# Layer 0 of a recurrent mixture-of-experts network: experts on sorted blocks of 256 rows, and the scan as a recurrence

## The chip, the cores and the metric

The program runs on one core of a Trainium2 chip. The metric is the device time of one execution in microseconds. The kernel before took 2905.15 us, the median of 3 runs (2904.44 to 2905.6).

The engines are TensorE (PE; its weight loads are shown apart as PEld), VectorE (DVE), ScalarE (ACT), GpSimd (POOL) and SyncE (SP), which only issues DMAs and waits here. Each runs its own list of instructions in order, and semaphores tie the lists together.

## The reference

The network has four layers. Each adds `mixer(xn) * silu(experts(xn))` or something like it to the stream `x`. Only layer 0 is touched. There `xn = layernorm(x)` with x of 2 sequences x 1024 tokens x 128 features (2048 tokens), and

```
# the scan (n = 16 states, A = -exp(A_log)); B, C: 16 columns each of xn @ W_x; delta = softplus(...)
dA_cumsum = exp(reverse cumsum of delta * A over the later tokens)      # of token t: all tokens after t
xs = cumsum(delta * u * B * dA_cumsum) / (dA_cumsum + 1e-12)
y  = sum over n of xs * C + u * D;   mixer = y @ W_out + b_out
# the experts: 8 of them, each token goes to its best 2, each with weight 0.5
h = gelu(x @ W1[e] + b1[e]);  h = gelu(h @ W2[e] + b2[e]);  out = h @ W3[e] + b3[e]   # 128 -> 512 -> 512 -> 128
x = x + mixer(xn) * silu(0.5 * (out of first + out of second expert))
```

All is float32.

## The kernel before

Activations lie transposed in SBUF: 128 features on the partitions, 2048 tokens along a "slot" (18 slots of 128 x 2048 float32). A chunk is 512 tokens. The work is cut into stages (`Stage`), each a block of instruction lists for all engines, with a barrier between two stages. No planner is used: the order on each engine is the order in which the Python loops issue.

`layer0` runs these stages: the first two experts' weights are fetched; layer norm; `router` (scores of 8 experts, the best two, their weights 0.5 turned so that experts lie on partitions, as bf16); `cast_selectors`; `spread_rows`, which spreads each expert's weight row over 128 partitions with selector matmuls; `scan_inputs` (delta, B and C); then `experts_and_scan`, the loop that this document is about; the output projection (`project`), and `merge` (silu, product, sum).

`experts_and_scan` computes every expert on every token and multiplies by the weight, which is 0 for most. It has 32 steps, one for each expert and chunk, and beside it the scan's 32 steps, one for each state and sequence (1024 tokens). In its iteration i, TensorE issues `spread_row` of B for scan step i-2 (two bf16 matmuls that copy a row over 128 partitions into banks 6 and 7), `first(i)` (4 matmuls of 512 columns), `second(i-1)` (16), `spread_row` of C, into the same two banks, and `third(i-2)` (4). The hidden groups of `first` and `second` go round banks 0 to 3, and ScalarE takes each with a GELU (L664). Between the second and third GELU of `second`, ScalarE does `decays`: it loads another function table, computes exponential (L682), logarithm (L687) and again an exponential (L689), that is dA_cumsum and the inverse of dA_cumsum + 1e-12, and loads the GELU table back. VectorE does for a scan step: product of du with B's banks (L714), product with the decay (L717), a running sum (`tensor_tensor_scan`, L719), product with C's banks (L723), and for an expert step it gates the result (L732) and adds it to the accumulator (L736). GpSimd multiplies the scan step by the inverse (L771) and adds it to y (L773). SyncE fetches an expert's 1.5 MB when the expert before it in the same half of the weight buffer is done.

Other lines that the rows name: L459 is an instruction of the router on 128 x 128 elements, L546 the sum in `merge`, L1040 and L1093 are ScalarE copies or activations of other layers, L1206 matmuls of 128 columns in layer 2, L1006 a DMA issue in layer 1.

Of the kernel before, what the change touches and what calls it, by code (L numbers as in the profile page):

```python
# [18 lines left out]
U32 = mybir.dt.uint32  # L19
AX = mybir.AxisListType  # L20
# [15 lines left out]
class Layout:  # L36
# [29 lines left out]
    ("iota", 128, 16), ("even", 128, 1), ("odd", 128, 1), ("eps_1e5", 128, 1), ("eps_scan", 128, 1),  # L66
    ("eps_wkv", 128, 1), ("start", 128, 16), ("zero", 128, 1),
# [62 lines left out]
class Arrivals:  # L130


    def __init__(self, nc, ctx):
# [4 lines left out]
        self.experts = [sems("experts0_loaded", 2), sems("experts1_loaded", 1), sems("experts2_loaded", 1),  # L138
# [177 lines left out]
def scan_inputs(kit, xn, low, delta, suffix, rows):  # L316

    nc = kit.nc
    with Stage(kit, "scan_in") as st:
        proj, low_ready, bc_ready, z_ready, z_copied = map(st.sem, ("proj", "low", "bc", "z", "z_copied"))  # L320
        neg_abs, exped, logged, own, a_exp = map(st.sem, ("neg_abs", "exped", "logged", "own", "a_exp"))
        block = st.block()
        bc = kit.slot(rows)[0:32, :]
# [12 lines left out]
        def _(act):  # L336
# [8 lines left out]
            for c in range(NC):  # L345
                act.wait_ge(neg_abs, c + 1)
                nc.scalar.activation(kit.chunk(suffix, c), kit.chunk(suffix, c), ACT.Exp).then_inc(exped, 1)
                act.wait_ge(exped, c + 1)
                nc.scalar.activation(kit.chunk(suffix, c), kit.chunk(suffix, c), ACT.Ln, bias=kit.c("ones")[:, 0:1]).then_inc(logged, 1)

        @block.vector
        def _(dve):
# [4 lines left out]
            nc.vector.tensor_scalar(kit.scratch[:, 16:32], kit.scratch[:, 0:NSTATE], -1.0, None, ALU.mult)  # L357
            for c in range(NC):
# [3 lines left out]
            for c in range(NC):  # L362
                dve.wait_ge(logged, c + 1)
                nc.vector.scalar_tensor_tensor(kit.chunk(delta, c), kit.chunk(delta, c), 0.0, kit.chunk(suffix, c),
                                               ALU.max, ALU.add).then_inc(own, 1)

# [126 lines left out]

def spread_rows(kit, name, stacked, matrices, outs):
# [59 lines left out]
E0_COLS = HID + HB * HID + HB * P  # L554
N_EXP0 = 8


def experts_and_scan(kit, dram, landed, xn, weights, acc, h1, h2, delta, rows, stacked, rest, du, suffix, y, halves):

    nc = kit.nc
    steps = [(e, c) for e in range(N_EXP0) for c in range(NC)]
    n_steps = len(steps)
    assert n_steps == NSTATE * BATCH
    w1 = [kit.experts[:, b * E0_COLS:b * E0_COLS + HID] for b in range(2)]
    w2 = [kit.experts[:, b * E0_COLS + HID:b * E0_COLS + HID + HB * HID].rearrange("p (k n) -> p k n", n=HID) for b in range(2)]  # L570
# [1335 lines left out]
```

## Time and profile before

| | |
|---|---|
| median of the runs | 2905.15 us |
| span of the profiled execution | 2905.5 us |
| TensorE busy, share of the span | 2558.6 us, 88% |
| VectorE | 1709.0 us, 59% |
| ScalarE | 1230.4 us, 42% |
| GpSimd | 282.6 us, 10% |
| mean granted TensorE clock | 0.889 of full speed |
| bytes moved by DMA | 53.50 MB |

The profile is of one execution. Busy times are sums over an engine's instructions; several engines are busy at the same time, so they don't add up to the span. The granted clock is 1.0 at 2.4 GHz and 0.5 at 1.2 GHz; means lie between. A float32 matmul appears as two MATMUL records (two passes over its columns); each record's duration includes the way through the array, so passes follow one another more closely than their durations say. "Idle before" is the time in which the engine stood before an instruction, with what released it; PEq is TensorE's sequencer, which mostly means a barrier between stages.

### The profile page before, as it was taken

To read this page: it belongs to the slowest core of one execution; us is meant where nothing else is said; L and a number is where in the kernel's file an instruction comes from. 1 tells how busy PE (TensorE), PEld (TensorE's weight loads), DVE (VectorE), ACT (ScalarE), POOL (GpSimd) and SP (SyncE) were. 2 spreads that over 40 slices of the span, in tenths; PEclk is the share of its full clock that TensorE was granted. 3 is DMA by queue.
4 is the path that set the end of the run, shared out by engine and by line. 5 is a ranking of instruction groups with operands and counts; after the bars stand their busy time and mean duration, and the time that the engine had idled before them with its cause. 6 is when DMAs were issued, how large, how long until landed. Compare 5 with 4: busy or idle time off the path is not lost. (4 is left out here: it accounts for less than half of the span.)

```text
span 2905.5 us, 30420 instructions
## 1 busy us (share of the span) xinstructions
PE 2558.6 (88%) x11560; PEld 1070.6 (37%) x11560; DVE 1709.0 (59%) x2356; ACT 1230.4 (42%) x1427; POOL 282.6 (10%) x350
## 2 busy tenths in 40 slices
PE   6899999999859999977997898766669999967997
PEld 3344444444322333323444634235512333223443
DVE  3324444344459888844554644598668888834333
ACT  2555555455423666662222222200214666652333
POOL 0012212112210000000000000041020000000000
PEclk6899999999977999996998978865668999986999
DMA  3000000000012222101000000000012222110000
GB/s 117 0 22 0 22 22 22 22 22 0 0 15 28 30 30 32 24 12 44 0 0 25 1 1 0 0 0 1 1 22 26 29 33 30 21 51 0 15 0 15
DMA packets 24673, 53.50 MB, mean 18 GB/s; under 512 B 11376, under 2 KB 11376, under 8 KB 22768
## 3 DMA queue, kind: packets, MB, share of 16 engines
q1 hardware_dynamic: 24384, 51.21, 9.4%
q8 instruction: 92, 1.51, 0.2%
q14 instruction: 53, 0.43, 0.0%
q10 hardware_dynamic: 144, 0.35, 0.0%
HBM read 27.03 MB, written 1.05 MB: 10 GB/s over the span
## 5 line engine op out<-in xcount | busy, mean ns | idle before, releaser
L977 DVE TENSOR_REDUCE scratch<-psum 128x1 f32<-128x512 f32 x1024 | 683.3, 691 | 93.9 <-PE psum L916 83.6
L1040 ACT ACTIVATE slots<-psum 128x1024 f32<-128x1024 f32 x512 | 523.8, 1024 | 339.4 <-PE psum L928 334.5
L603 PE MATMUL psum<-slots,experts 128*128 128x512 f32 x1280 | 560.1, 597 | 11.4 <-PEq L115 6.9
L916 PE MATMUL psum<-slots 96*128 96x512 bf16 x1024 | 426.5, 418 | 45.6 <-DMA slots<-experts 30.6
L603 PEld LDWEIGHTS psum<-slots,experts 128*128 128x128 f32 x1280 | 244.9, 192 | 311.3 <-issue 301.4
L895 PE MATMUL psum<-slots 128*32 128x256 f32 x4096 | 325.9, 391 | 1.8 <-ACT slots L1040 1.7
L664 ACT ACTIVATE slots<-psum,small_sb 128x512 f32<-128x512 f32 x256 | 172.2, 686 | 323.6 <-PE psum L603 323.2
L928 PE MATMUL psum<-slots 99*128 99x512 bf16 x1024 | 309.0, 383 | 0.0
L916 PEld LDWEIGHTS psum<-slots 96*128 96x128 bf16 x1024 | 99.1, 97 | 353.8 <-DVE scratch L977 237.5
L717 DVE TENSOR_TENSOR slots<-slots 128x1024 f32<-128x1024 f32 x32 | 39.2, 1225 | 306.9 <-ACT slots L682 306.9
L895 PEld LDWEIGHTS psum<-slots 128*32 128x32 f32 x4096 | 81.2, 108 | 218.8 <-issue 201.1
L1653 DVE TENSOR_TENSOR slots<-slots 128x2048 f32<-128x2048 f32 x32 | 73.3, 2292 | 150.1 <-ACT slots L1645 150.1
L1645 ACT ACTIVATE slots<-psum,small_sb 128x512 f32<-128x512 f32 x128 | 87.9, 687 | 136.1 <-PE psum L1627 136.1
L1093 ACT ACTIVATE slots<-psum 128x512 f32<-128x512 f32 x100 | 59.7, 597 | 196.8 <-PE psum L1076 196.8
L1101 DVE TENSOR_TENSOR slots<-slots,psum 128x512 f32<-128x512 f32 x100 | 68.8, 688 | 123.3 <-ACT slots L1093 123.3
L771 POOL TENSOR_TENSOR slots<-slots 128x1024 f32<-128x1024 f32 x32 | 75.0, 2343 | 612.9 <-DVE slots L723 612.9
L288 PE MATMUL psum<-slots,small_sb 128*128 128x512 f32 x112 | 64.9, 741 | 71.1 <-PEq L115 71.1
L928 PEld LDWEIGHTS psum<-slots 99*128 99x128 bf16 x1024 | 95.8, 99 | 83.3 <-issue 32.0
L1627 PE MATMUL psum<-slots,experts 128*128 128x512 f32 x256 | 116.9, 601 | 2.6 <-PEq L115 2.6
L627 PE MATMUL psum<-slots,experts 128*128 128x512 f32 x256 | 116.8, 599 | 0.0
L1634 PE MATMUL psum<-slots,experts 128*128 128x512 f32 x256 | 115.3, 594 | 0.0
L1075 PE MATMUL psum<-slots,experts 128*128 128x512 f32 x200 | 105.4, 609 | 5.3 <-PEq L115 5.3
(247 smaller groups left out, 2775.9 us busy)
## 6 DMA issues: line engine op xcount, KB each, us to landing
slots<-experts SPq DMA_DIRECT2D x384, 48.0 KB
experts<-experts_in SPq DMA_DIRECT2D x8, 1536.0 KB, 6.6
slots<-scratch SPq DMA_DIRECT2D x256, 1.5 KB
slots<-slots SPq DMA_DIRECT2D x128, 32.0 KB
experts<-experts_in SPq DMA_DIRECT2D x8, 512.0 KB, 5.0
experts<-experts_in SPq DMA_DIRECT2D x1, 3072.0 KB, 9.7
small_sb<-small_in SPq DMA_DIRECT2D x1, 1927.0 KB, 10.5
slots<-sel_in SPq DMA_DIRECT2D x1, 1920.0 KB, 18.8
```

What stands on the lines that cost most here:

```text
L603: last = nc.tensor.matmul(kit.bank(g % 4), lhs, rhs, start=n == 0, stop=n == len(operands) - 1)
L627: last = nc.tensor.matmul(kit.bank(4 + i % 2), w3[e % 2][:, k, :], kit.chunk(h2[i % 2], k), start=k == 0, stop=k == HB - 1)
L664: nc.scalar.activation(out, kit.bank(g % 4), ACT.Gelu, bias=bias).then_inc(gelu_done, 1)
L895: last = nc.tensor.matmul(kit.bank(6 + c)[32 * j:32 * j + 32, at:at + CH // 2], v[:, KT * b + t, h // 2 * 2:h // 2 * 2 + 2, :], probs[:, ( ...
L916: nc.tensor.matmul(kit.bank(c), qs[0:PAIR_ROWS, r, t * P:(t + 1) * P], ks[0:PAIR_ROWS, r, c * CH:(c + 1) * CH], start=True, stop=True).the ...
L928: last = nc.tensor.matmul(banks_b[u % 2][:, c * CH:(c + 1) * CH], ks[0:FULL_ROWS, r, t * P:(t + 1) * P], qs[0:FULL_ROWS, r, c * CH:(c + 1) ...
L977: nc.vector.tensor_reduce(half_max[:, i % 2, t, c:c + 1], kit.bank(c), AX.X, ALU.max, negate=True).then_inc(maxed, 1)
L1040: nc.scalar.activation(probs[:, u % RING, :], banks_b[u % 2], ACT.Exp, scale=scale).then_inc(exped, 1)
L1075: nc.tensor.matmul(kit.bank(2 * (i % 2)), weight(gate(m)), kit.chunk(xn, c), start=True, stop=True)
L1627: nc.tensor.matmul(kit.bank(m), w1(e, m), kit.chunk(xn, c), start=True, stop=True).then_inc(hidden, 1)
L1634: last = nc.tensor.matmul(kit.bank(4 + c), w2(e, k), kit.chunk(hidden_slots[(i - 1) % 2], k), start=False, stop=e == n_exp - 1 and k == HB ...
L1645: nc.scalar.activation(kit.chunk(hidden_slots[i % 2], m), kit.bank(m), ACT.Relu, bias=kit.w("f_b1")[:, HB * e + m:HB * e + m + 1]).then_in ...
```

## The change

The loop's experts run on rows sorted by expert. What is new, in the order of the program:

- `start_rows` fills a table in DRAM with 5888 empty rows of 129 words (3 MB) and brings a code for each of 2 x 2048 token choices into SBUF; `await_rows` waits for the codes. The prefetch of two experts' weights is gone.
- `sort_tokens` takes the place of `router` and `spread_rows`: scores, best two, and then for each token and choice the place in an order sorted by expert, where each expert's rows begin at a multiple of 256 (ranks by a matmul with a strictly triangular matrix and running sums). It also turns the tokens so that a token is a row, and computes for each of the 23 blocks which expert it belongs to.
- `scan_inputs` also issues 32 indirect DMAs on GpSimd (`indirect_dma_start`), each of which scatters 128 token rows to their places in DRAM, and does what the loop's head did before: splitting B and C in bf16 parts, the reverse running sum, du and y.
- `experts_and_scan` runs 23 blocks of 256 rows. SyncE reads a block's expert from SBUF into a register, and fetches that expert's weights (three pieces, 1.64 MB in all, with the biases) and the block's rows. TensorE turns the rows back, and runs the three layers on 256 columns; the third has the hidden units as its stationary operand, so that rows come out as rows. Hidden groups go round three banks, B and C have two banks each. GpSimd scatters the results to DRAM with two indirect DMAs a block.
- The scan is a recurrence: `scan = decay * scan + w`, with decay = exp(delta * A) of the token itself, in the one scan instruction. The factor dA_cumsum / (dA_cumsum + 1e-12) is a share, 0.5 * (1 + tanh(...)), computed on ScalarE; the 0.5 goes into du. Scan step k stands at half 3k/2 of the loop (rounded down; an iteration has two halves), so four steps fall on three blocks.
- `combine` fetches both results of each token, adds and turns them on TensorE, and applies silu(0.5 * ...) on ScalarE; `gate_residual` has only the product and the sum. The expert buffer has 6416 columns instead of 6144.

The core of the diff:

```diff
+BLOCKS0 = (TOP0 * TOK + 8 * (ROWS0 - 1)) // ROWS0
+TAGGED = P + 1
+X_RING = 5
+        @block.gpsimd                                  # in scan_inputs
+        def _(pool):
+            pool.wait_ge(arrivals.filled, 16)
+            for j in range(NT):
+                for k in range(TOP0):
+                    nc.gpsimd.indirect_dma_start(slots_dram, bass.IndirectOffsetOnAxis(ap=places[:, k, j:j + 1], axis=0),
+                                                 sorted_rows[:, k, j, :], None).then_inc(arrivals.scattered, 16)
...
+    def scan_steps(i, half):
+        return [k for k in range(n_steps) if 3 * k // 2 == 2 * i + half]
+            def fetch(n, b):                           # SyncE
+                e = sp.value_load(block_experts[:, b:b + 1], min_val=0, max_val=N_EXP0 - 1)
+                piece = dram[bass.ds(e, 1), :, starts[n]:starts[n] + PIECES0[n]].rearrange("a p n -> p (a n)")
+                sp.dma_start(ring[n][b % 2], piece).then_inc(landed[n][b % 2], 16)
+            for b in range(2):
+                fetch(0, b)
+            sp.wait_ge(arrivals.scattered, 16 * TOP0 * NT)
+            for b in range(2):
+                fetch_rows(b)
...
+            def third(b):                              # TensorE
+                w = ring[2][b % 2]
+                pe.wait_ge(landed[2][b % 2], 16 * (b // 2 + 1))
+                pe.wait_ge(gelu_done, min(8 * (b + 1) + 4, 8 * n_blocks))
+                pe.wait_ge(x_ready, min(b + 4, n_blocks))
+                if b >= 1:
+                    pe.wait_ge(taken, b)
+                for h in range(2):
+                    for k in range(HB):
+                        last = nc.tensor.matmul(kit.bank(3)[:, h * P:(h + 1) * P], second_hidden[b % 2][:, k, h * P:(h + 1) * P],
+                                                w[:, k * P:(k + 1) * P], start=k == 0, stop=k == HB - 1)
+                last.then_inc(expert_out, 1)
+            def spread_step(k):
+                for banks, row, free, done in ((4, k // 2, b_used, b_spread), (6, NSTATE + k // 2, c_used, c_spread)):
+                    if k >= 1:
+                        pe.wait_ge(free, k)
+                    for c in range(2):
+                        at = k % 2 * SEQ + c * CH
+                        last = nc.tensor.matmul(kit.bank(banks + c), kit.sel[0:96, row, :], parts[:, at:at + CH], start=True, stop=True)
+                    last.then_inc(done, 1)
+            turn_rows(0)
+            for i in range(n_blocks + 2):
+                for k in scan_steps(i, 0):
+                    spread_step(k)
+                if i < n_blocks:
+                    first(i)
                 for m in range(HB):
+                    if 1 <= i <= n_blocks:
+                        second(i - 1, m)
+                    if m == 1 and i + 1 < n_blocks:
+                        turn_rows(i + 1)
+                for k in scan_steps(i, 1):
+                    spread_step(k)
                 if i >= 2:
                     third(i - 2)
...
+            def decays(steps):                         # ScalarE
+                for k in steps:
+                    if k >= 3:
+                        act.wait_ge(shared, k - 2)
+                    if k == steps[0]:
+                        nc.scalar.preload_act_table_set("exp_and_others")
+                    of = slice(k % 2 * SEQ, (k % 2 + 1) * SEQ)
+                    nc.scalar.activation(decay[k % 3], kit.slot(delta)[:, of], ACT.Exp,
+                                         scale=a_neg[:, k // 2:k // 2 + 1]).then_inc(decay_ready, 1)
+                    nc.scalar.activation(share[k % 3], kit.slot(suffix)[:, of], ACT.Tanh, bias=kit.c("half_log_eps"),
+                                         scale=a_half[:, k // 2:k // 2 + 1]).then_inc(share_ready, 1)
+                for m in range(HB):
+                    if 1 <= i <= n_blocks:
+                        w = ring[1][(i - 1) % 2]
+                        gelu(second_hidden[(i - 1) % 2][:, m], w[:, HB * HID + m:HB * HID + m + 1])
+                    if m == 1 and i > 0 and steps:
+                        decays(steps)
+            def scan_step(k):                          # VectorE
...
+                nc.vector.tensor_tensor(w, kit.slot(du)[:, at:at + SEQ], b_banks, ALU.mult).then_inc(b_used, 1)
+                nc.vector.tensor_tensor_scan(scan, decay[k % 3], w, 0.0, ALU.mult, ALU.add).then_inc(scanned, 1)
+                nc.vector.scalar_tensor_tensor(w, share[k % 3], 1.0, scan, ALU.add, ALU.mult).then_inc(shared, 1)
+                nc.vector.tensor_tensor(w, w, c_banks, ALU.mult).then_inc(c_used, 1)
+            take_rows(0)
+            for i in range(n_blocks + 2):
+                for k in scan_steps(i, 0):
+                    scan_step(k)
+                if i + 1 < n_blocks:
+                    take_rows(i + 1)
+                for k in scan_steps(i, 1):
+                    scan_step(k)
                 if i >= 2:
+                    take_result(i - 2)
```

`turn_rows(b)` is two transposes of a block's rows into bank 3, `take_rows(b)` VectorE's copy of them to SBUF, `take_result(b)` its addition of the third bias on the way from bank 3. On GpSimd an iteration has `add_step(k)`, y += w (1024 columns), for its steps, and then `give_back(i - 2)`, the two indirect DMAs.

## Rows read from the trace of the kernel before

**Rows 1.** Busy time by stage: stretch, its length, each engine's busy us (instructions), clock, DMA share, GB/s
```profile
28.70:48.80 20.10, 10.13 (x48) 9.50 (x48) 9.04 (x56) 1.02 (x1) 1.38 (x1) 0.51 0.00 0
48.80:67.80 19.00, 14.56 (x32) 3.77 (x32) 9.17 (x4) 7.51 (x4) 0.00 (x0) 0.50 0.00 1
67.80:88.40 20.60, 13.65 (x24) 3.89 (x25) 8.33 (x13) 11.59 (x19) 0.00 (x0) 0.75 0.00 0
88.40:796.30 707.90, 694.69 (x1665) 306.54 (x1665) 292.31 (x198) 367.54 (x422) 150.46 (x64) 0.99 0.04 14
...
803.20:811.20 8.00, 0.02 (x1) 0.06 (x1) 5.27 (x8) 3.47 (x5) 0.00 (x0) 0.77 0.00 0
811.20:2905.50 2094.30, 1804.37 (x9736) 736.32 (x9736) 1375.38 (x2065) 832.49 (x968) 130.52 (x281) 0.87 0.11 17
```

**Rows 2.** Timeline of TensorE, three stretches of the loop: start, us, instruction, count, idle before
```profile
102.94 16.38 PE L603 MATMUL psum<-slots,experts 128*128 128x512 f32 x32 [4.58 <-ACT slots L664]
...
399.58 16.47 PE L603 MATMUL psum<-slots,experts 128*128 128x512 f32 x38
...
416.33 3.60 PE L627 MATMUL psum<-slots,experts 128*128 128x512 f32 x8
419.76 0.60 PE L634 MATMUL psum<-slots,sel_sb 96*128 96x512 bf16 x2
420.20 17.33 PE L603 MATMUL psum<-slots,experts 128*128 128x512 f32 x40
...
786.00 0.60 PE L634 MATMUL psum<-slots,sel_sb 96*128 96x512 bf16 x2 [4.05 <-DVE slots L714]
786.44 5.29 PE L627 MATMUL psum<-slots,experts 128*128 128x512 f32 x8
```

**Rows 3.** Groups of the loop by form, 88 to 796 us: count, busy us, mean ns, idle before
```profile
L664 ACT ACTIVATE slots<-psum,small_sb 128x512 f32<-128x512 f32 x256 | 172.2, 686 | 323.6 <-PE psum L603 323.2
...
L773 POOL TENSOR_TENSOR slots<-slots 128x1024 f32<-128x1024 f32 x32 | 75.5, 2359 | 2.5
L771 POOL TENSOR_TENSOR slots<-slots 128x1024 f32<-128x1024 f32 x32 | 75.0, 2343 | 612.9 <-DVE slots L723 612.9
L719 DVE TENSOR_TENSOR_SCAN slots<-consts_sb,slots 128x1024 f32<-128x1024 f32 x32 | 73.3, 2291 | 1.1
L736 DVE TENSOR_TENSOR slots<-slots,scratch 128x512 f32<-128x512 f32 x28 | 67.8, 2422 | 1.0
...
L664 ACT ACT_TABLE_LOAD x32 | 41.1, 1283 | 1.5 <-PEq L115 1.0
...
L717 DVE TENSOR_TENSOR slots<-slots 128x1024 f32<-128x1024 f32 x32 | 39.2, 1225 | 306.9 <-ACT slots L682 306.9
...
L682 ACT ACTIVATE slots<-slots,scratch 128x1024 f32<-128x1024 f32 x32 | 36.7, 1148 | 0.4
L689 ACT ACTIVATE slots<-slots 128x1024 f32<-128x1024 f32 x32 | 33.8, 1056 | 1.0
```

**Rows 4.** Timeline of TensorE in layer 2: matmuls of 128 columns, two passes each
```profile
1603.56 1.95 PE L1206 MATMUL psum<-slots 128*128 128x128 f32 x16
```

**Rows 5.** Groups of the whole span, on ScalarE, without a bias from SBUF
```profile
L1040 ACT ACTIVATE slots<-psum 128x1024 f32<-128x1024 f32 x512 | 523.8, 1024 | 339.4 <-PE psum L928 334.5
...
L1093 ACT ACTIVATE slots<-psum 128x512 f32<-128x512 f32 x100 | 59.7, 597 | 196.8 <-PE psum L1076 196.8
```

**Rows 6.** DMA issues (KB, us to landing), and one issue in SyncE's timeline
```profile
experts<-experts_in SPq DMA_DIRECT2D x8, 1536.0 KB, 6.6
...
879.79 0.67 SPq L1006 DMA_DIRECT2D slots<-experts  x1
```

**Rows 7.** Timeline of the router: a vector instruction on 128 x 128 elements
```profile
39.39 0.29 DVE L459 TENSOR_TENSOR slots<-consts_sb,slots 128x128 f32<-128x128 f32 x1
```

**Rows 8.** Groups of the merge, 803 to 811 us, where GpSimd is idle
```profile
L546 DVE TENSOR_TENSOR slots<-slots 128x512 f32<-128x512 f32 x4 | 2.8, 692 | 0.1
```

More of the change, by code:

```diff
@@ L725, in gate @@
-            def gate(i):
-                e, c = steps[i]
-                dve.wait_ge(expert_out, i + 1)
-                out = kit.chunk(acc, c) if e == 0 else gated
-                if i > NC:
-                    dve.wait_ge(own, i - NC)
-                nc.vector.scalar_tensor_tensor(out, kit.bank(4 + i % 2), kit.w("e_b3")[:, e:e + 1],
-                                               weights[e][:, c * CH:(c + 1) * CH], ALU.add, ALU.mult).then_inc(taken, 1)
-                if e > 0:
-                    dve.wait_ge(taken, i + 1)
-                    nc.vector.tensor_tensor(kit.chunk(acc, c), kit.chunk(acc, c), gated, ALU.add).then_inc(own, 1)
@@ new lines, in combine, with _ @@
+def combine(kit, name, results_dram, top, scale, func, rows_at, dst):
+    nc = kit.nc
+    rows = flat_slots(kit, rows_at, top).rearrange("p (k j n) -> p k j n", k=top, n=P)
+    per = NT // NC
+    with Stage(kit, name) as st:
+        loaded = [st.sem(f"loaded{c}") for c in range(NC)]
+        summed = st.sem("summed")
+        block = st.block()
+        @block.sync
+        def _(sp):
+            for c in range(NC):
+                for k in range(top):
+                    from_rows = results_dram[k * TOK + c * CH:k * TOK + (c + 1) * CH].rearrange("(j p) n -> p j n", p=P)
+                    sp.dma_start(rows[:, k, c * per:(c + 1) * per, :], from_rows).then_inc(loaded[c], 16)
+        @block.tensor
+        def _(pe):
+            for c in range(NC):
+                pe.wait_ge(loaded[c], 16 * top)
+                for j in range(per):
+                    for k in range(top):
+                        last = nc.tensor.matmul(kit.bank(c)[:, j * P:(j + 1) * P], rows[:, k, c * per + j, :], kit.c("ident"),
+                                                start=k == 0, stop=k == top - 1)
+                last.then_inc(summed, 1)
+        @block.scalar
+        def _(act):
+            for c in range(NC):
+                act.wait_ge(summed, c + 1)
+                nc.scalar.activation(kit.chunk(dst, c), kit.bank(c), func, scale=scale)
@@ new lines, in gate_residual, with _ @@
+def gate_residual(kit, name, x, s, g):
+    nc = kit.nc
+    with Stage(kit, name) as st:
+        gated = st.sem("gated")
+        block = st.block()
+        @block.vector
+        def _(dve):
+            for c in range(NC):
+                nc.vector.tensor_tensor(kit.chunk(s, c), kit.chunk(s, c), kit.chunk(g, c), ALU.mult).then_inc(gated, 1)
+            for c in range(NC):
+                dve.wait_ge(gated, c + 1)
+                nc.vector.tensor_tensor(kit.chunk(x, c), kit.chunk(x, c), kit.chunk(s, c), ALU.add)
@@ L1680, in layer0 @@
     await_small(kit, arrivals)
-    weights = [kit.slot(3 + e // 2).bitcast(BF16)[:, e % 2 * TOK:(e % 2 + 1) * TOK] for e in range(N_EXP0)]
-    router(kit, "r0", XN, "tokens", None, 8, "half", rows=None, stacked=8, work=9, tmp=10)
+    await_rows(kit, arrivals)
+    sort_tokens(kit, "r0", XN, "tokens", TOP0, ROWS0, BLOCKS0, work=3, tokens=tokens, places=places, block_experts=block_experts)
     cast_selectors(kit, arrivals, SEL_SLOT)
-    spread_rows(kit, "sp0", 8, range(8), weights)
-    scan_inputs(kit, XN, low=14, delta=10, suffix=11, rows=15)
```

464 lines of the change are left out of this document (297 added, 167 removed), and 1 row of the table SMALL.

## The prediction

> **What bounds the kernel now.** I read the stage windows first [rows 1]. Layer 0 ends at 811.2 us; the other 2094.3 us belong to layers that the change doesn't touch. Its largest part by far is the loop that holds experts and scan, 707.9 us, in which TensorE is busy 694.7 at a granted clock of 0.99. The timeline of TensorE [rows 2] shows no pause in a step: 38 passes of L603 follow one another in 16.47 us. A float32 matmul of 512 columns is two passes, each (16.47 - 0.17)/38 = 0.43 us. A step has 4 + 16 + 4 such matmuls (20.6 us) and four bf16 spreads (0.88; two stand between 419.76 and 420.20), 21.5 us; 32 steps give 687. The groups of the loop [rows 3] show the others waiting: ScalarE stands 323.6 us before L664, VectorE 306.9 before L717 (ended by the decay, L682), GpSimd 612.9 before L771. So TensorE alone bounds the loop, and each matmul removed shortens it until another chain ends last. One execution is used throughout: its span, 2905.5 us, is 0.35 above the median of the runs, 2905.15, so nothing is added for what lies around it.
>
> **The expert loop: the work.** All 8 experts on 2048 columns (16,384 columns) become 23 blocks of 256 rows (5888). The figures:
> - First layer F: 4 matmuls of 256 columns, half of 0.86 each, 1.72 us. Second layer: 16, 6.87 us. Turning rows: 2 passes of 128 columns, and the third layer T: 8 matmuls, 16 passes, at (1.95 - 0.17)/16 = 0.11 a pass [rows 4]: 0.22 and 1.78. A block is 10.6 us.
> - A scan step's spreads S stay at 0.88 us.
> - The GELU of 256 columns: 512 cost 0.686 and 512 more columns 0.427 (1.024 - 0.597) [rows 3, 5], so 0.686 - 0.213 = 0.47.
> - Decay and share on ScalarE: the exponential with a scale from SBUF 1.15; the tanh has a second such operand, and one costs 0.09 (1.148 against 1.056), so 1.24; two table loads of 1.28 around each burst as before [rows 3]. Logarithm and second exponential go.
> - VectorE: product with B 1.22, scan 2.29, product with (1 + share) 1.23, product with C 1.22: 5.96 us in a chain, 6.05 with its hand-overs [rows 3]. The scan now reads two streams from SBUF; I price it as L719. GpSimd keeps one addition of 2.36.
>
> Four steps fall on three blocks: TensorE 3 x 10.6 + 4 x 0.88 = 35.3 us, VectorE 24.2 and six small copies of some 0.4, ScalarE 24 x 0.47 + 4 x 2.39 + 6 x 1.28 = 28.5. TensorE would still be the bound, but its program order makes it wait. ScalarE's program has a block's decays behind the second GELU of the second layer **of the same iteration**, while the step that needs them stands at its head on TensorE and VectorE.
>
> **The loop, one period of three iterations**, from the head of the first (it has steps a and b, the second c at its end, the third d at its head):
> - S(a) to 0.88, F to 2.6, second layer and turning to 9.7. Its second group ends at 6.0 and its GELU at 6.7, so the table is there at 8.0, decay a at 9.15, share 10.35, b's pair 12.75, table 14.0. VectorE: scan of a 9.15 to 11.45, products to 13.95. S(b)'s second half needs that bank: TensorE stands from 10.1 to 14.0 (**3.9**). T to 16.3. Step b on VectorE: its scan waits for the addition on GpSimd (to 16.35), ends its chain at 21.15.
> - Second iteration: F to 18.0, second layer to 25.1, S(c) at once. Decays of c at 23.4 to 25.75. Chain c ends 31.7.
> - T to 27.8, then S(d) wants C's bank: 28.2 to 31.7 (**3.5**). F to 33.9, second layer to 41.0; decay d is ready at 40.45, chain d ends 45.2. Only behind it VectorE copies the next block's rows, and T waits for that copy: 41.0 to 45.65 (**4.65**).
>
> 12.05 us of pauses make the period 47.4. Behind pauses of this size the granted clock has dropped: after 4.58 us of waiting 32 passes took 16.38 where 32 x 0.43 + 0.17 = 13.9 would do (2.5 lost), after 4.05 us 8 passes took 5.29 against 3.60 (1.7 lost) [rows 2]. I take 2.3 us for six pauses in ten, 4.2 a period (none to all: 0 to 7): 51.5 or so. Eight periods are 412. The first iteration has no second layer and its decays come first (-8.8), the first T's and the last F lack (-3.5), the last block's result, its return to memory and the wait for it add 8: **408 us**, a change of -300 (ends: -334 without any clock loss, -270 with all of it and 2 us of lock conflicts a period). Weights: 23 x 1.64 MB, a block each 17 us; 1536 KB landed in 6.6 us [rows 6], so they hide if SyncE's reading of the expert's number takes under some 3 us; if not, the block waits for them.
>
> **What stands before the loop.**
> - Sorting replaces the router. Same logits, maxima and indices; then a chain of some 20 vector instructions and three small matmuls in place of 16 turned tiles and their copy. Instructions of this kind take up to 0.29 us [rows 7]. +2 us. The token codes are 4096 elements of 4 bytes behind a fill of 3 MB on one queue, and a barrier now waits for them: +4 (0 to 12).
> - Spreading the weights goes: -19.0, a stage of its own [rows 1].
> - The scan's inputs took 20.6 us [rows 1]. VectorE's part grows by 2 scans, 2 subtractions, du, y and 2 more subtractions, 13.1 us (they ran under the loop's first matmuls before). Beside it GpSimd issues 32 indirect DMAs, which no row shows. Below stands a plain issue on SyncE, 0.67 us; above, GpSimd's 2.36 us for 1024 columns [rows 3, 6]. I take 1.4, nearer the middle: 32 x 1.4 + 2 = 46.8, so GpSimd ends this stage, +26 (ends: +13, when VectorE ends it, and +57).
> - The Trainium skill (SBUF — State Buffer, "SBUF: two separate sides") says that GpSimd can't write a DMA's descriptors while VectorE holds the shared port. The trace has the lock the other way round: L736 takes 2.42 us beside L773, and the same form 0.69 (L546) without it [rows 3, 8]. By that rule GpSimd would stand for the 13.1 us and for the eight older instructions of 0.69, 19 us, and the kernel would take 2659; the sum doesn't take it.
> - The first block's rows must be scattered, fetched, turned and copied before F: +6.
>
> **Behind the loop.** Combine is new: 8 DMAs (a first wait of 2.5 us), then 64 passes of 128 columns at 0.11, or at 0.22 at half clock; TensorE comes cold, so 11; the last Silu, barrier: +17 (10 to 25). W_out stays. The gate loses its Silu and table load: 8 additions and products of 0.69 and a start, -1.5.
>
> **Sum** of the changes: 6 - 19 + 26 + 6 - 300 + 17 - 1.5 = -265.5; 2905.5 - 265.5 = **2640 us**. All ends low and high give some 2550 and 2730.
>
> **Rivals.**
> - *The pauses vanish*: the chains run a block behind and TensorE alone bounds. 8 x 35.3 = 282 for the loop, 2514. For it: the busy sums. Against: the order above leaves no room.
> - *TensorE stays at half clock.* For: in the spreading stage it was busy 14.56 of 19.0 us at a clock of 0.50 all through [rows 1]. Against: here 8.6 us stand without a pause, and after 4.58 us of waiting it recovered. A period would be 2 x 35.3 + 3, the loop 586, the kernel about 2820.
> - *Indirect DMAs cost 2.4 to 4 us each*: 2670 to 2725.
> - **Slower**: *the indirect DMA's price decides.* GpSimd builds 128 destinations one by one. At T us each the first stage grows by 32 x (T - 1.4), and the loop's period becomes GpSimd's 6T + 9.4 once that passes 51.5 (T = 7). Gain and loss meet at T = 8.1; at 8.5 it is 227 + 72 us over my sum, 2939. For: it is work per row. Against: 64 ns a row is far above anything GpSimd shows (2.3 ns a column).
>
> **Chances.** Forecast (2585 to 2670) 0.62; indirect DMAs dearer 0.18; half clock 0.09; no pauses 0.08; slower 0.03. The range of 8 in 10 leaves out most of the two outer cases: 2570 to 2735. A difference under 0.2% (6 us) is what a measurement of this kernel can't tell; no case lies there. Faster 0.97, same 0.00, slower 0.03.
>
> **What would show it.** In the profile after: 23 x 8 GELUs of 0.47 us; a loop of about 408 us with three pauses of TensorE in each 51 us, ended by L714's successor (C's bank) twice and by the row copy once; scans of 2.29 us; the decay as releaser of the scan; GpSimd's issue as the end of the scan-input stage. It is wrong if TensorE's idle share in the loop is under 15%, if the loop's clock is under 0.7, if the sort and scan-input stages together exceed 90 us, or if SyncE's weight DMAs appear as releasers of TensorE.

## The result, and the profile after

The changed kernel takes 2651.44 us (2645.92 to 2652.35, 4 runs) where the kernel before took 2905.38 on the same chip: a ratio of 0.9122, 95% interval 0.9109 to 0.9135. The forecast was 2640, range 2570 to 2735. The profiled execution has a span of 2643.9 us, 261.6 less than the profile before; the sum had -265.5. It is the fastest of the four: by the medians the change is -253.9 us, 11.4 short of the sum.

The stages of the kernel after, in the columns of [rows 1]: sorting; the scan's inputs with the scattering of rows; the first block's rows; the loop; the combination; the output product; the gate; the other layers.

```profile
30.20:51.90 21.70, 11.34 (x54) 10.70 (x55) 12.75 (x74) 4.04 (x9) 0.00 (x0) 0.59 0.00 1
51.90:102.50 50.60, 13.73 (x24) 3.87 (x24) 20.92 (x24) 17.56 (x24) 37.56 (x32) 0.60 0.13 42
102.50:108.80 6.30, 0.48 (x2) 0.42 (x3) 0.00 (x0) 6.19 (x6) 0.00 (x0) 0.50 0.62 153
108.80:532.20 423.40, 320.84 (x1461) 262.51 (x1459) 212.33 (x174) 209.99 (x291) 120.05 (x78) 0.87 0.33 102
532.20:545.80 13.60, 8.87 (x64) 8.68 (x65) 0.00 (x0) 3.67 (x5) 0.00 (x0) 0.75 0.55 154
545.80:550.60 4.80, 3.67 (x8) 1.43 (x8) 1.50 (x2) 1.38 (x2) 0.00 (x0) 1.00 0.00 0
550.60:555.80 5.20, 0.00 (x0) 0.01 (x1) 4.90 (x8) 0.00 (x0) 0.00 (x0) 0.71 0.00 0
555.80:2643.90 2088.10, 1793.79 (x9736) 734.22 (x9736) 1374.97 (x2065) 832.95 (x968) 130.98 (x281) 0.87 0.11 17
```

Against [rows 1]: the scan's inputs start at 51.9 instead of 67.8 (-15.9), take 50.6 instead of 20.6 (+30.0), then come 6.3 for the first rows, a loop of 423.4 instead of 707.9 (-284.5) and 13.6 for the combination. The loop's clock fell from 0.99 to 0.87 and TensorE's busy share from 98% to 76%: what was a loop without a gap now has them. Its timeline shows which, over one period of three iterations (start, us, instruction, count, idle before and its releaser):

```profile
309.50 3.75 PE L827 MATMUL psum<-experts,slots 128*128 128x128 f32 x16 [4.78 <-DVE slots L917]
313.05 1.42 PE L837 MATMUL psum<-slots,sel_sb 96*128 96x512 bf16 x4
314.31 5.38 PE L791 MATMUL psum<-slots,experts 128*128 128x256 f32 x24
...
327.61 1.04 PE L837 MATMUL psum<-slots,sel_sb 96*128 96x512 bf16 x2 [3.82 <-DVE slots L913]
328.44 3.13 PE L827 MATMUL psum<-experts,slots 128*128 128x128 f32 x16
...
341.15 1.95 PE L827 MATMUL psum<-experts,slots 128*128 128x128 f32 x16
...
347.04 0.60 PE L837 MATMUL psum<-slots,sel_sb 96*128 96x512 bf16 x2 [3.50 <-DVE slots L913]
347.48 7.03 PE L791 MATMUL psum<-slots,experts 128*128 128x256 f32 x24
```

L827 is the third layer, L837 a spread, L791 the first and second layers; x24 are 24 passes, two to a matmul. There are three pauses, of 4.78, 3.82 and 3.50 us (forecast 4.65, 3.9, 3.5), the first ended by the row copy (L917), the other two by the product with C (L913), as foreseen. What stands behind each pause is slow: the third layer takes 3.75 or 3.13 us there and 1.95 where nothing waited, 24 passes of the first two layers 7.03 instead of 5.38. The pattern repeats from 148.31 to 470.00, six periods in 321.7 us: 53.6 each, 51.5 forecast.

The groups of the loop by form, which answer to [rows 3] (count, busy us, mean ns, idle before):

```profile
L863 ACT ACTIVATE slots<-psum,experts 128x256 f32<-128x256 f32 x184 | 82.5, 473 | 199.4 <-PE psum L791 199.0
L907 DVE TENSOR_TENSOR_SCAN slots<-slots 128x1024 f32<-128x1024 f32 x32 | 79.8, 2492 | 124.3 <-issue 68.7 <-ACT slots L874 55.0
L945 POOL TENSOR_TENSOR slots<-slots 128x1024 f32<-128x1024 f32 x32 | 75.3, 2352 | 280.5 <-DVE slots L913 280.5
...
L951 POOL DMA_INDIRECT results<-scratch,slots x46 | 44.8, 973 | 28.1 <-DVE scratch L924 18.5 <-issue 7.5 <-POOL slots L945 1.9
...
L910 DVE SCALAR_TENSOR_TENSOR slots<-slots 128x1024 f32<-128x1024 f32 x32 | 39.2, 1225 | 1.1
...
L876 ACT ACTIVATE slots<-slots,consts_sb,scratch 128x1024 f32<-128x1024 f32 x31 | 38.0, 1226 | 0.0
```

The GELU of 256 columns takes 0.473 us (0.47 forecast), 184 of them; the tanh 1.23 (1.24); the new product 1.225 (1.23). The scan takes 2.49 on average (2.29 forecast); "What the runs showed of the hardware" has the reason. ScalarE and VectorE are busy half of the loop, GpSimd 28%, TensorE 76%: no engine is full.

### The profile page after: what moved, and what is told of

Same layout as the page of the kernel before. It is cut to its first block and busy times, and to the rows that moved or that the text cites. A ratio compares the mean times of both kernels' runs of the same rounds, so it can differ in the third digit from the quotient of the medians.

```text
span 2643.9 us, 30512 instructions
## 1 busy us (share of the span) xinstructions
PE 2168.4 (82%) x11396; PEld 1030.3 (39%) x11396; DVE 1635.4 (62%) x2357; ACT 1081.1 (41%) x1310; POOL 288.8 (11%) x395
## 2 busy tenths in 40 slices
DMA packets 50611, 92.14 MB, mean 35 GB/s; under 512 B 18224, under 2 KB 28208, under 8 KB 46736
## 5 line engine op out<-in xcount | busy, mean ns | idle before, releaser
L1275 ACT ACTIVATE slots<-psum 128x1024 f32<-128x1024 f32 x512 | 524.2, 1024 | 338.8 <-PE psum L1163 334.0
L791 PE MATMUL psum<-slots,experts 128*128 128x256 f32 x920 | 218.8, 395 | 0.0
L791 PEld LDWEIGHTS psum<-slots,experts 128*128 128x128 f32 x920 | 180.3, 201 | 31.9 <-issue 5.0
L863 ACT ACTIVATE slots<-psum,experts 128x256 f32<-128x256 f32 x184 | 82.5, 473 | 199.4 <-PE psum L791 199.0
L907 DVE TENSOR_TENSOR_SCAN slots<-slots 128x1024 f32<-128x1024 f32 x32 | 79.8, 2492 | 124.3 <-issue 68.7
L1880 ACT ACTIVATE slots<-psum,small_sb 128x512 f32<-128x512 f32 x128 | 88.0, 687 | 136.1 <-PE psum L1862 136.1
L1862 PE MATMUL psum<-slots,experts 128*128 128x512 f32 x256 | 116.9, 601 | 2.6 <-PEq L116 2.6
L1869 PE MATMUL psum<-slots,experts 128*128 128x512 f32 x256 | 115.3, 594 | 0.0
L1310 PE MATMUL psum<-slots,experts 128*128 128x512 f32 x200 | 105.6, 610 | 5.3 <-PEq L116 5.3
L1311 PE MATMUL psum<-slots,experts 128*128 128x512 f32 x200 | 103.9, 601 | 0.0
```

The lines of the kernel that those rows point to most:

```text
L791: last = nc.tensor.matmul(kit.bank(g % HIDDEN)[:, 0:ROWS0], lhs, rhs, start=n == 0, stop=n == len(operands) - 1)
L863: nc.scalar.activation(out, kit.bank(g % HIDDEN)[:, 0:ROWS0], ACT.Gelu, bias=bias).then_inc(gelu_done, 1)
L1275: nc.scalar.activation(probs[:, u % RING, :], banks_b[u % 2], ACT.Exp, scale=scale).then_inc(exped, 1)
L1310: nc.tensor.matmul(kit.bank(2 * (i % 2)), weight(gate(m)), kit.chunk(xn, c), start=True, stop=True)
L1311: nc.tensor.matmul(kit.bank(2 * (i % 2) + 1), weight(up(m)), kit.chunk(xn, c), start=True, stop=True).then_inc(product, 1)
L1862: nc.tensor.matmul(kit.bank(m), w1(e, m), kit.chunk(xn, c), start=True, stop=True).then_inc(hidden, 1)
```

## The experiments

A gain "against the changed kernel" is the difference of two ratios times 2905 us, so that different chips can be compared; the changed kernel's ratio is 0.9122. The layers that no edit touches took between 2088.1 and 2097.0 us in the profiles of these kernels, so a difference of a few us between two totals says nothing; where it matters, the start of the combination is given (536.03 us in the changed kernel), which lies ahead of them. The expectations number the pauses in the order in which a period has them: first 3.82, second 3.50, third 4.78.

**e1: the decays one iteration earlier.** In the changed kernel ScalarE computes a block's decays behind the second GELU of the iteration that needs them at its head.

```
-                steps = scan_steps(i, 0) + scan_steps(i, 1)
                 if i == 0:
-                    decays(steps)
+                    decays(scan_steps(0, 0) + scan_steps(0, 1))
+                steps = scan_steps(i + 1, 0) + scan_steps(i + 1, 1)
...
-                    if m == 1 and i > 0 and steps:
+                    if m == 1 and steps:
                         decays(steps)
```

> The decays and shares of an iteration's scan steps are issued one iteration earlier on ScalarE; nothing else moves. Theory (TensorE's program order waits for chains that wait for late decays): the first and third pause of a period (3.82 and 4.78 us) go, with the clock that each costs (2.1 us), the second (3.5 us, C's banks between neighbouring steps) stays; ScalarE's double burst now holds the hidden banks for 2 us once a period. Period 53.6 -> 43, kernel 85 us faster than the changed kernel, about 2566. Rival (the clock loss has another cause than the pauses): 8 x (8.6 - 2) = 53 us faster only, 2598. Rival (VectorE's chains, not the decays, set the pauses): no change.

Measured: 2571.2 us (2566.59 to 2576.02), ratio 0.8858 (0.8842 to 0.8875), 77 us against the changed kernel. The combination starts at 453.72, 82.3 us earlier. TensorE's timeline:

```profile
276.41 5.05 PE L791 MATMUL psum<-slots,experts 128*128 128x256 f32 x22 [1.36 <-ACT slots L863]
...
303.26 1.03 PE L837 MATMUL psum<-slots,sel_sb 96*128 96x512 bf16 x2 [3.50 <-DVE slots L913]
304.09 6.39 PE L791 MATMUL psum<-slots,experts 128*128 128x256 f32 x24
...
318.60 5.05 PE L791 MATMUL psum<-slots,experts 128*128 128x256 f32 x22 [1.36 <-ACT slots L863]
```

The pauses of 4.78 and 3.82 us are gone and one of 1.36 is new: ScalarE's burst for two steps holds back a GELU. The period is 42.1 us (43 expected). So two of the three pauses hung on when the decays were computed, not on how long any instruction took.

**e2: the head step's C spread behind the second layer's first group.** The pause of 3.50 us is TensorE waiting at the head of an iteration for VectorE to finish with C's bank.

```
                 for k in scan_steps(i, 0):
-                    spread_step(k)
+                    spread_step(k, "b")
...
                         second(i - 1, m)
+                    if m == 0:
+                        for k in scan_steps(i, 0):
+                            spread_step(k, "c")
```

> The spread of C of a step at the head of an iteration is issued behind the second layer's first group instead of at once; nothing else moves. Theory: only the second pause (3.5 us) goes, with its clock (2.1 us): 8 x 5.6 = 45 us faster, about 2606. Rival (clock not tied to the pauses): 28 us, 2623. Rival (the pause only moves, since step d's chain then ends later and T waits longer for the row copy behind it): under 10 us.

Measured: 2610.45 us (2603.14 to 2613.14), ratio 0.898 (0.896 to 0.8999), 41 us gained. The pause of 3.50 is gone, the others stand:

```profile
290.99 3.46 PE L827 MATMUL psum<-experts,slots 128*128 128x128 f32 x16 [4.79 <-DVE slots L921]
...
308.65 1.03 PE L838 MATMUL psum<-slots,sel_sb 96*128 96x512 bf16 x2 [3.82 <-DVE slots L917]
```

**e3: both edits together.**

> Both edits: decays one iteration ahead and the late spread of C. Theory: no pause is left but the 2 us behind ScalarE's double burst; TensorE's 35.3 us a period and little else: period 37.5, loop about 297 us instead of 423, kernel about 2525, granted clock of the loop 0.97 or more. Rival (another chain is close behind: VectorE with GpSimd's lock, 27 to 32 us a period, or the weight DMAs, 1.64 MB in 12 us): period 41 or more, above 2555.

Measured: 2532.93 us (2529.41 to 2538.03), ratio 0.8726 (0.8708 to 0.8745), 115 us gained; 77 and 41 make 118. The gains add up, since each edit takes away its own pauses. What is left:

```profile
254.59 2.02 PE L827 MATMUL psum<-experts,slots 128*128 128x128 f32 x16 [1.67 <-DVE slots L921]
...
292.29 2.02 PE L827 MATMUL psum<-experts,slots 128*128 128x128 f32 x16 [1.62 <-DVE slots L921]
```

A period is 37.7 us, and behind a pause of this size the third layer takes 2.02 us, not 3.75. The loop ran at full clock: 1.00 between 145 and 400 us. The combination starts at 420.25, 115.8 us earlier than in the changed kernel.

**e4: the pauses kept, filled with useless matmuls.** This prices the clock by itself: 7, 7 and 10 matmuls whose result nobody reads stand ahead of the three waits.

```
+            def keep_busy(n):
...
+                for _ in range(n):
+                    nc.tensor.matmul(kit.bank(group[0] % HIDDEN)[:, 0:ROWS0], kit.c("ident"), kit.slot(xn)[:, 0:ROWS0], start=True, stop=True)
...
+                    if banks == 6 and k % 2 == 1 and k > 1:
+                        keep_busy(7)
...
+                if i % 3 == 2 and i < n_blocks:
+                    keep_busy(10)
```

> The changed kernel with useless matmuls of 256 columns issued in each of the three pauses (7, 7 and 10 of 0.43 us, all shorter than the pause), their result overwritten. Theory (each pause costs its length and 2.1 us of half clock behind it): the waits stay where they are, the clock of the loop rises from 0.87 to 0.97 or more, the period falls from 53.6 to 47.4: 8 x 6.2 = 50 us faster, about 2601. Rival (the missing time is not clock but lock conflicts and hand-overs): same as the changed kernel within 6 us, or slower.

Measured: 2615.03 us (2612.78 to 2616.95), ratio 0.9001 (0.8986 to 0.9016), 35 us gained with more work. The three places, the third layer's first and once more a period later:

```profile
244.66 2.02 PE L827 MATMUL psum<-experts,slots 128*128 128x128 f32 x16 [0.47 <-DVE slots L927]
...
260.68 0.61 PE L845 MATMUL psum<-slots,sel_sb 96*128 96x512 bf16 x2 [0.79 <-DVE slots L923]
...
278.71 0.60 PE L845 MATMUL psum<-slots,sel_sb 96*128 96x512 bf16 x2 [0.48 <-DVE slots L923]
...
292.99 2.02 PE L827 MATMUL psum<-experts,slots 128*128 128x128 f32 x16 [0.47 <-DVE slots L927]
```

The period is 292.99 - 244.66 = 48.3 instead of 53.6, and the granted clock of the loop's middle (148 to 486 us) is 1.00 instead of 0.88 (148 to 470). The waits keep their length, filled or not: from the last 16 passes of the second layer to the third layer 8.41 us here and 8.40 in the changed kernel, from the last spread to the one that waits for the product with C 4.40 (4.41) and, a pause later, 4.10 (4.10). So 5.3 us a period, 1.8 a pause on average, are what half clock behind the pauses cost. The expectation of 2601 was 14 us too good: it took 8 periods at 6.2 us, and the runs have 5.3 us in the 7.2 periods between the first third layer and the combination, which starts 36.9 us earlier.

**s1: the scan's new form alone, in the kernel before.** The recurrence and the tanh share replace logarithm and quotient; the experts stay as they were.

```
-                nc.vector.tensor_tensor(work, work, decay, ALU.mult).then_inc(decayed, 1)
+                nc.vector.tensor_tensor_scan(scan, decay, work, 0.0, ALU.mult, ALU.add).then_inc(decayed, 1)
...
-                nc.gpsimd.tensor_tensor(tmp, work, inv, ALU.mult).then_inc(weighted, 1)
-                pool.wait_ge(weighted, i + 1)
```

> The kernel before with one part of the change alone: its scan as a recurrence, with a share from one tanh; the experts stay whole. Theory: in that kernel TensorE alone bounds the loop (694.7 us busy of 707.9) and ScalarE, VectorE and GpSimd stand waiting for it, so shorter chains on them buy nothing but a few us of the tail behind the last matmul: 2897 to 2905 us, within 0.3% of before. Rival: the scan's new form carries a part of the gain by itself, 20 us or more (then TensorE did wait for chains in the kernel before, and the profile would show pauses that go).

Measured: 2904.16 us (2901.42 to 2905.83, 11 runs) beside 2905.84, ratio 1.0 (0.9991 to 1.0009). The row for the window of the fourth of [rows 1]:

```profile
88.40:796.30 707.90, 697.02 (x1669) 307.55 (x1670) 245.80 (x199) 337.07 (x391) 74.99 (x32) 0.99 0.04 14
```

GpSimd's work is halved (150.46 to 74.99), VectorE has 46 us less, ScalarE 30. The window is that of before; in this run the output projection's first matmul stands at 791.99 instead of 796.30, so the loop is 4.3 us shorter. Nearly all of it lies in the tail: TensorE's pause before the last spread is 2.27 us instead of 4.05 (the last but one line of [rows 2]), and the last 8 passes take 3.60 instead of 5.29. Up to 781 us the two kernels are 0.3 us apart, since TensorE is busy throughout. Half of the change, put into the kernel before, is worth these few us of tail, which the totals can't tell from nothing.

**s2: the blocks with the old scan.** The other half undone: the lines of the old scan (exponential, logarithm, exponential; running sum; GpSimd's product) put back into the changed kernel.

> The changed kernel with the other part undone: sorted blocks, but the scan by exponential, logarithm, quotient and running sum again. Theory: the three pauses of TensorE in a period hang on when the decays are computed and on VectorE's chain, and that chain is no shorter in the old form (product, product, running sum, product with C: some 6 us); ScalarE's burst grows by about one exponential of 1.06 us a step and GpSimd gets one product of 2.36 back, both beside TensorE's work. So the loop changes by a few us only: about 2655, 2645 to 2670. Rival: ScalarE's longer burst stands on the path at every decay (step b's decays behind step a's) and the loop gets more than 60 us longer, 2710 and more: then the scan's new form is what makes the blocks pay.

Measured: 2664.03 us (2663.41 to 2664.93), ratio 0.9172 (0.9158 to 0.9186): 15 us slower than the changed kernel.

```profile
355.89 0.60 PE L838 MATMUL psum<-slots,sel_sb 96*128 96x512 bf16 x2 [3.50 <-DVE slots L918]
...
371.84 3.75 PE L828 MATMUL psum<-experts,slots 128*128 128x128 f32 x16 [4.80 <-DVE slots L922]
...
390.50 0.65 PE L838 MATMUL psum<-slots,sel_sb 96*128 96x512 bf16 x2 [3.83 <-DVE slots L918]
```

The same three pauses at the same length; the period is 54.7 (152.80 to 481.09, six of them). Of the 12.8 us by which its combination starts later (548.80 against 536.03), 4.5 are there at the first third layer (152.80 against 148.31), 6.6 come in those six periods, and 1.7 behind them. Of the 4.5, 1.4 stand already at the loop's first matmul (109.70 against 108.32); s3, whose scan is the new one, has such a delay too (its first scattering DMA at 54.21 against 52.63), so the old scan isn't needed for it. The other 3.1 are one pause, 6.41 us where the changed kernel has 4.23, behind a scan of 4.31 us that runs beside GpSimd's second instruction of the step, and 24 passes at 7.95 instead of 7.03 behind the pause. So the blocks carry nearly all of the gain, and the scan's new form some 6% of it.

**s3: half of the scattering DMAs.** The rows of the second choice are not placed and the combination reads the first choice's results twice.

```
-                for k in range(TOP0):
+                for k in range(1):
```

> The changed kernel with 16 of its 32 scattering DMAs: the rows of each token's second choice are not placed, and the combination reads the first choice's results twice; the loop still works on 23 blocks. Theory: the stage of the scan's inputs ends with GpSimd, which issues one such DMA each 1.26 us from 52.6 us on; with 16 of them it would be through at about 74, and VectorE's own work of 20.9 us and its hand-overs end the stage, near 85: 15 us less, 2636 us. Rival: the stage is set by VectorE or by the arrival of the rows, and nothing goes: 2648 to 2653.

Measured: 2632.5 us (2628.75 to 2641.21), ratio 0.906 (0.9045 to 0.9075), 18 us gained. The stage and the arrival of the first rows, against 50.60 + 6.30 before the edit, and the loop's first matmul, here and then in the changed kernel:

```profile
51.90:92.20 40.30, 13.70 (x24) 3.88 (x24) 22.22 (x25) 23.19 (x29) 18.05 (x16) 0.63 0.17 49
```

```profile
92.29 0.69 PE L801 MATMUL psum<-consts_sb,slots 128*128 128x128 f32 x2 [25.09 <-DMA slots<-slots]
```

```profile
108.32 0.69 PE L801 MATMUL psum<-consts_sb,slots 128*128 128x128 f32 x2 [42.67 <-DMA slots<-slots]
```

The first matmul of the loop starts 16.0 us earlier, though the scattering began 1.6 later (54.21 against 52.63). In the changed kernel VectorE's last instruction of the stage ends at 84.8 and GpSimd's last DMA at 99.6: GpSimd's issue ends the stage. With 16 DMAs it is through at 76.8, and VectorE ends the stage at 86.3, as the theory had it.

**e5: e3, and the row copy first.** The last pause of e3 is ended by the row copy, which VectorE has behind a scan step in every third iteration.

```
+                copy_first = i % 3 == 2
+                if copy_first and i + 1 < n_blocks:
+                    take_rows(i + 1)
                 for k in scan_steps(i, 0):
                     scan_step(k)
-                if i + 1 < n_blocks:
+                if not copy_first and i + 1 < n_blocks:
```

> Both moves (decays one iteration earlier, the head step's second C spread behind the next block's first group), and in each third iteration VectorE copies the next block's rows before its scan step and not behind it. Theory: the one pause that is left in the kernel with both moves, 1.67 us of TensorE before the third layer, ended by that copy, goes with the clock loss behind it: 1.6 us off a period of 37.75, about 13 us: 2520 (2512 to 2526). Rival: VectorE's chain of two scan steps beside GpSimd's additions is itself late, and the pause only moves from the row copy to the product with C: no change from 2533.

Measured: 2536.29 us (2528.78 to 2538.62), ratio 0.873 (0.8713 to 0.8746): the same as e3. The pause moved, and neither to the copy nor to the product with C:

```profile
216.49 0.59 PE L791 MATMUL psum<-slots,experts 128*128 128x256 f32 x2
...
218.88 3.32 PE L791 MATMUL psum<-slots,experts 128*128 128x256 f32 x14 [1.79 <-ACT slots L867]
```

ScalarE's timeline beside it:

```profile
210.80 0.47 ACT L867 ACTIVATE slots<-psum,experts 128x256 f32<-128x256 f32 x1 [1.87 <-PE psum L791]
211.29 1.28 ACT L876 ACT_TABLE_LOAD   x1
...
217.06 1.28 ACT L867 ACT_TABLE_LOAD   x1
```

TensorE has run out of hidden banks behind the burst of two steps' decays, 7.06 us from 211.29 to 218.35. Two chains had been late by nearly the same amount. My theory fell; the rival had the result and the wrong engine.

**e6 and e7: a burst for each step.** e6 is e5 with four single bursts a period instead of one double and two single ones; e7 is e6 with the row copy last.

```
+            bursts = [{4: 1, 8: 2}, {6: 3}, {6: 0}]
...
+                if burst.get(4, n_steps) < n_steps:
+                    decays([burst[4]])
...
-                    if m == 1 and steps:
-                        decays(steps)
+                    if burst.get(5 + m, n_steps) < n_steps:
+                        decays([burst[5 + m]])
```

> The kernel with both moves and the row copy first, whose last pause (1.79 us, TensorE waits for a GELU) stands behind ScalarE's burst of two steps' decays: 2 table loads and 4 instructions, 7.06 us between two GELUs. Here each step's decays are a burst of their own (4.9 us), four in a period instead of three, set where each step needs them. Theory: with the third hidden bank a burst of 4.9 us is hidden, as the single bursts of that kernel are; ScalarE has 2.57 us more to do in a period of 36, 31 us in all; the period falls from 37.75 to 36.0, 8 times 1.7 = 14 us less: 2522 (2515 to 2530). Rival: step b's decays, now computed behind the first layer's GELUs of its own iteration, come too late for its chain or hold up the second layer's GELUs, and TensorE waits there instead: 2535 or more.

> The same single bursts, with the row copy behind the scan step in every iteration again. Theory: VectorE's chain of two steps is spread out by the later decays of step b, but the copy stands again behind the head step's chain, and the wait of 1.67 us before the third layer comes back in each period: 2535, 10 to 15 us over the version with the copy first. Rival: with step c's decays no longer early, the chains no longer crowd and the copy is in time: the same as the version with the copy first, within 4 us.

Measured: e6 2550.68 us (2546.73 to 2552.8), ratio 0.8779 (0.8767 to 0.8791), 14 us worse than e5 where 14 us better were expected; e7 2564.0 (2560.07 to 2565.63), ratio 0.882 (0.8808 to 0.8832), 13 us over e6 as expected. In e6:

```profile
237.11 1.46 PE L791 MATMUL psum<-slots,experts 128*128 128x256 f32 x6
240.57 5.84 PE L791 MATMUL psum<-slots,experts 128*128 128x256 f32 x18 [2.00 <-ACT slots L867]
```

The burst behind which it waits is a single one, of 4.9 us, but it stands behind the last GELU of an iteration (235.15 to 240.04). There TensorE has only spreads, the third layer and the first groups ahead of it; behind the second GELU of the second layer, where the single bursts of e5 stand, it has two more groups as well. The clock takes its part too: in three of the seven periods the 18 passes behind this pause take 5.84 us, as here, at a granted clock of 0.70, and in the others they run at full clock (4.15 us). The rival named a wait on ScalarE, but at step b's burst; it came at step c's. And the row copy, worth nothing in e5 against e3, is worth 13 us between e7 and e6, which ran on one chip: in e7 both pauses stand, 1.63 to 1.64 (L924, the copy) and 2.0 (L867), at different places of the period. The best version is e3, and e5 with it.

## Why the prediction was right

By its own steps:

- **TensorE bounds the loop of before.** Shown by s1: shorter chains on three engines change nothing up to the tail.
- **The front, -13 forecast, -15.9 measured; the rows +6, +6.3 measured.** The spreading stage's 19.0 went, sorting is 1.6 us longer than the router was, and it starts 1.5 later; the barrier behind codes and fill cost less than the 4 us allowed.
- **The scan's inputs, +26 forecast, +30.0 measured.** The bound was named rightly (s3). An indirect DMA has a price of 0.96 us and 0.30 of idle, 1.26 where I took 1.4; 32 of them would be 40.3. They took 47.0, from 52.63 to 99.64, and then 2.9 to the end of the stage. The 7 us between are DMAs that took longer than 0.96 us beside instructions of VectorE; the sum took no such lock. GpSimd's timeline, then VectorE's:

```profile
71.18 0.96 POOL L338 DMA_INDIRECT slots<-slots,scratch  x1 [0.31 <-issue]
72.44 2.84 POOL L338 DMA_INDIRECT slots<-slots,scratch  x1 [0.30 <-issue]
75.59 1.90 POOL L338 DMA_INDIRECT slots<-slots,scratch  x1 [0.30 <-issue]
77.80 2.48 POOL L338 DMA_INDIRECT slots<-slots,scratch  x1 [0.31 <-issue]
```

```profile
71.50 0.69 DVE L389 SCALAR_TENSOR_TENSOR slots<-slots 128x512 f32<-128x512 f32 x1 [0.58 <-ACT slots L365]
72.23 4.50 DVE L393 TENSOR_TENSOR_SCAN slots<-consts_sb,slots 128x1023 f32<-128x1023 f32 x2
```

- An indirect DMA that starts 0.2 us into a scan takes 2.84 us. The rule of the Trainium skill (SBUF — State Buffer, "SBUF: two separate sides"), which the sum had set aside, says that GpSimd can't write a DMA's descriptors while VectorE holds the shared port. The trace agrees, but at 7 us and not the 19 worked out from it: the 32 together were busy 37.56 us where 32 x 0.96 = 30.7. Six us of it stand in the five DMAs beside VectorE's long instructions (72.4 to 84.5); the rest is mostly in two DMAs that started under an instruction L385 of 0.69 us and took 1.17 and 1.41. Beside the four instructions L389, as short, the DMAs took 0.96 as ever, but each of these had started 0.3 us before its L389. So what counts in these rows is which of the two was first. In s3 the one DMA that starts 0.2 us into the same scan takes 2.86 us; no run took VectorE's work away from beside the DMAs, so the lock as the cause is read from timelines alone. The too-dear 1.4 (4.5 us too much over 32 DMAs) and the missing lock (6.9 too little) nearly cancelled, which was luck.
- **The loop, -300 forecast, -284.5 measured.** Work (35.3) and pauses (12.05 forecast, 12.10 measured) were right in size, place and releaser. The mis-sized term is the clock: I took 2.3 us for six pauses in ten, 4.2 a period, and e4 measures 5.3, and the rows of after agree (a third layer at 3.75 and 3.13 instead of 1.95, a spread of a step at 1.42 instead of 1.03, 24 passes at 7.03 instead of 5.38: 5.0 us, with two spreads at 1.04 instead of 0.60 some 5.5). Each pause costs less than I took, 1.8 us, but each of the three pays. The other 0.7 us by which 53.6 passes 35.3 + 12.1 + 5.5 are small delays, for which the sum had no term; e3, with hardly any clock loss, has them too (37.7 - 1.6 = 36.1). Half of the two us missing a period is the clock, and two us a period make up the 15 us. The prediction names the releaser of the C pauses as L714's successor; it is the product with C, the successor of L723.
- **No transfer in the way.** A block's three loads take 5.1, 2.9 and 2.8 us, and no weight DMA releases TensorE in the loop, though the program moves 92.14 MB instead of 53.50. The page's DMA issues:

```profile
experts<-experts_in SPq DMA_DIRECT2D x23, 1026.0 KB, 5.1
...
experts<-experts_in SPq DMA_DIRECT2D x23, 320.0 KB, 2.9
experts<-experts_in SPq DMA_DIRECT2D x23, 258.0 KB, 2.8
```

- **The combination, +17 forecast, +13.6 measured**: 64 passes in 8.87 us, and 3.8 of waiting for rows. TensorE's whole wait is 11.56 us, from 524.47 to 536.03; the first 7.7 lie in the loop's window, where the sum had 8 for the tail. **The output product and the gate, -1.5 forecast, -4.9 measured**: 2.1 of that is the product, which runs at a clock of 1.00 behind the combination and of 0.68 before. **The other layers** took 6.2 us less, for which no step stood. Their program is the same, and they took 2088.1 us here, the least of all profiles, and up to 2097.0 (s3) in the others: this is the spread between executions and no gain.

The errors are -3, +4, +15.5, -3.4, -3.4, and -6.2, which leaves 4 us in the sum: the pauses were foreseen, the small total error is partly luck. The 6.2 us above all are the luck of one execution; by the medians the error is 11.4 us, 2651.4 against 2640.

Two ends of the prediction are added up wrongly. All the clock loss and 2 us of locks a period make 8 x 56.3 - 4.3 = 446 for the loop, a change of -262 and not -270; and the low ends of its terms (-34, -4, -13 and -7 us) give 2582, not 2550. Neither enters the forecast.

The rivals: *the pauses vanish* (2514) did not come by itself, but e3 shows that they could, at 2533. *Half clock throughout* fell: 0.87 in the loop. *Indirect DMAs dear*, and with them the *slower* case, fell: 1.26 us against the 8.1 from which that case would have decided.

## What to carry to other kernels

When an engine that was full gets half the work, price the new loop by walking through the engines' program orders, not by busy sums: the sums said 282 us, the walk 408 (34 of them half clock behind the pauses), the chip 423. The pauses so found are the next gain: moving two groups of instructions, none of them faster, was worth 115 us, nearly half of what the whole change brought. Before removing a pause, look for the second-latest chain as well: in e5 it was as late as the first, and the move bought nothing.

## What the runs showed of the hardware

- An indirect DMA of 128 rows costs GpSimd 0.96 us and 0.30 of idle, and up to 2.84 when it starts under a scan on VectorE. With GpSimd first, VectorE waits: step b's scan began 1.41 us into an addition of 2.36 and took 3.10 instead of 2.29 (24 scans at 2.29 and 8 at 3.10 give the mean of 2.49). The timelines of VectorE and GpSimd in the loop of after:

```profile
322.75 2.29 DVE L907 TENSOR_TENSOR_SCAN slots<-slots 128x1024 f32<-128x1024 f32 x1 [7.45 <-ACT slots L874]
...
329.05 3.10 DVE L907 TENSOR_TENSOR_SCAN slots<-slots 128x1024 f32<-128x1024 f32 x1
```

```profile
327.64 2.36 POOL L945 TENSOR_TENSOR slots<-slots 128x1024 f32<-128x1024 f32 x1 [11.39 <-DVE slots L913]
```

- s1 shows this by an edit: L736, the sum of 128x512, takes 2.42 us on average in the kernel before, where it starts under GpSimd's second instruction of a step, and 0.75 where that instruction is gone. 28 of them make up the 46 us that VectorE has less.
- A scan with two streams from SBUF takes as long as one with a constant and a stream: 2.29 us for 1024 columns, in s1 as in the kernel before.
- The same pause does not always cost the clock: behind the 3.50 us of e1 a pair of spreads takes 1.03 us in five periods and 0.61 or 0.60 in two (219.09 and 345.45), and a pause of 2.00 us in e6 cost 1.7 us of half clock in three periods of seven, while the 1.6 to 1.8 us of e3 and e5 cost next to nothing (in e3 a third layer of 2.02 instead of 1.95).
